# Second attention layer of a two-layer kernel reordered into 64 slots, one for each batch and quad of heads

**Trace summary.** The page is one execution under the profiler, slowest core; times in us unless marked ns, Lnnn a source line. Parts: engine busy times, 40 slices in busy tenths (PEclk is TensorE's granted clock), DMA queues, the critical chain, the costliest instruction groups (busy, mean ns, idle before and its releaser), DMA issues. The chain is left out here.

```text
span 1417.6 us, 23337 instructions
## 1 busy us (share of the span) xinstructions
PE 1313.3 (93%) x8306; PEld 1154.2 (81%) x8306; DVE 877.1 (62%) x1975; ACT 767.7 (54%) x2113; POOL 457.4 (32%) x436
## 2 busy tenths in 40 slices
PE   3899999999999699999999889999999997898998
PEld 2688888888888578888888768888797886788986
DVE  4688888888887567434332534565556556666647
ACT  4577777777777343322322555565555564434542
POOL 1365465455556233000000012222322323363430
PEclk8899999999999989999999989999999999999999
DMA  6000000000001300200000200000100024013334
GB/s 244 8 1 1 9 1 0 7 0 0 0 0 31 65 1 31 89 1 0 0 1 1 68 9 1 8 1 1 38 1 12 20 83 119 13 61 102 121 108 143
DMA packets 42627, 49.65 MB, mean 35 GB/s; under 512 B 13696, under 2 KB 35145, under 8 KB 41770
## 3 DMA queue, kind: packets, MB, share of 16 engines
q1 hardware_dynamic: 38746, 38.07, 8.9%
q0 software_dynamic: 3792, 10.40, 2.0%
HBM read 35.97 MB, written 12.49 MB: 34 GB/s over the span
## 5 line engine op out<-in xcount | busy, mean ns | idle before, releaser
L855 POOL TENSOR_TENSOR probs_a<-probs_a,rden_a 128x512 f32<-128x512 f32 x128 | 133.8, 1046 | 376.4 <-DVE rden_a L814 376.4
L96 PE MATMUL bank<-wvo_hi,pc_hi_a 128*128 128x256 f32 x512 | 150.5, 294 | 1.9 <-DVE pc_lo_a L821 1.9
L98 PE MATMUL bank<-wvo_hi,pc_lo_a 128*128 128x256 f32 x512 | 143.2, 280 | 0.0
L97 PE MATMUL bank<-wvo_lo,pc_hi_a 128*128 128x256 f32 x512 | 143.2, 280 | 0.0
L1209 ACT ACTIVATE act_g_f<-bank 128x512 f32<-128x512 f32 x64 | 38.2, 597 | 188.5 <-PE bank L98 188.5
L1266 DVE TENSOR_TENSOR hid_f<-act_g_f,bank 128x512 f32<-128x512 f32 x64 | 44.0, 688 | 142.6 <-ACT act_g_f L1209 142.6
L821 DVE TENSOR_TENSOR pc_lo_a<-bank,pc_hi_a 128x512 fp32r<-128x512 f32 x128 | 87.9, 686 | 69.9 <-ACT pc_hi_a L741 69.8
L741 ACT ACTIVATE pc_hi_a<-bank 128x512 fp32r<-128x512 f32 x128 | 76.6, 599 | 96.7 <-PE bank L98 93.5
L733 ACT ACTIVATE probs_a<-bank,nbias_a,q_r_a 128x128 f32<-128x128 f32 x256 | 114.5, 474 | 21.5 <-DVE nbias_a L808 21.5
L817 DVE TENSOR_TENSOR pt_lo_a<-bank,pt_hi_a 128x512 fp32r<-128x512 f32 x128 | 87.7, 685 | 57.2 <-ACT pt_hi_a L738 56.9
L738 ACT ACTIVATE pt_hi_a<-bank 128x512 fp32r<-128x512 f32 x128 | 76.4, 597 | 66.9 <-PE bank L660 66.1
(11 more groups left out here) (295 smaller groups left out, 4042.9 us busy)
## 6 DMA issues: line engine op xcount, KB each, us to landing
xs_raw_f<-rows_in SPq DMA_DIRECT2D x39, 129.0 KB
q_raw_p<-in_L_xattn_Wq SPq DMA_DIRECT2D x4, 1024.0 KB, 8.5
y_tok_f<-rows_out SPq DMA_DIRECT2D x4, 1024.0 KB, 9.1
we_raw<-in_L_ffn_We_gate_up SPq DMA_DIRECT2D x2, 1408.0 KB, 11.4
o_raw_p<-in_L_xattn_Wo SPq DMA_DIRECT2D x1, 2048.0 KB, 10.3
x_sb<-in_x SPq DMA_DIRECT2D x4, 512.0 KB, 13.8
ctx_raw_a<-in_ctx SPq DMA_DIRECT2D x8, 256.0 KB, 2.9
o_early<-in_L_xattn_Wo SPq DMA_DIRECT2D x1, 2048.0 KB, 14.2
```

The costliest lines, as they stand in the source:

```text
L96: nc.tensor.matmul(out, w[0], x[0], start=start, stop=False)
L97: nc.tensor.matmul(out, w[0], x[1], start=False, stop=False)
L98: return nc.tensor.matmul(out, w[1], x[0], start=False, stop=stop)
L855: nc.gpsimd.tensor_tensor(probs[:, i % 2, :, :], probs[:, i % 2, :, :], scale, ALU.mult).then_inc(sem("probs_scaled"), 1)
```

**Old kernel.**

| | before |
|---|---|
| median of three runs | 1421.8 us |
| the profiled execution: time / span | 1419.4 / 1417.6 us |
| TensorE matmul busy | 1313.3 us (93%) |
| VectorE busy | 877.1 us (62%) |
| ScalarE busy | 767.7 us (54%) |
| GpSimd busy | 457.4 us (32%) |
| mean granted TensorE clock | 0.976 |
| first and last score product of the second attention | 826.2 and 1172.7 us |

**Computes.**

```python
x = x + tanh(g_xattn[0]) * xattn0(layernorm(x), ctx)      # 16 heads of 128, q and k normalised
x = x + tanh(g_ffn[0])   * ffn0(layernorm(x))             # 4-bit weights, gelu
x = x + tanh(g_xattn[1]) * xattn1(layernorm(x), ctx, key_mask)
x = x + tanh(g_ffn[1])   * ffn1(layernorm(x))             # shared expert + top 2 of 8 routed experts

def xattn1(t, ctx, mask):      # t (16,128,256), ctx (16,128,128), 16 heads, 8 kv heads
    q = t @ Wq ; k = repeat(ctx @ Wk, 2) ; v = repeat(ctx @ Wv, 2)
    s = where(mask, q @ k.T / sqrt(128), -inf)
    return softmax(s) @ v @ Wo

def ffn1(t):
    probs = softmax(t @ W_router.T) ; weights, experts = top_k(probs, 2)
    return sigmoid(t @ W_sgate.T) * shared(t) + sum(weights * expert(t))
```

**Change tried.** The second attention gets one flat list of steps. One slot stands for one batch and quad: T, Th, Tl, then W of the quad before, the rest of the exponentials of the next unit (EX), S of the unit after it, R and Rp of the next unit, Sm, C, Ch, Cl, the first exponential of the unit two ahead (EA), and one projection Q. The layer norm is cut into statistics of one batch (LA), moments (LM) and the scaling of one batch (LB); the norm of the routing likewise (NA, NM, NB); PL is in two; the masking of the context (CM) is apart from its split (CN). These pieces are put into given slots. The epilogue E of a group moves from the third to the fourth unit of the next group's first quad; VectorE meets it right after Tl of that unit and waits there for the last head's W. The scatter of group 2 goes into the routed feed-forward. The key mask is still a product of TensorE, and every product and every elementwise operation is kept.

```diff
+        for b in range(GB):
+            self.batch_statistics(m, b)
+        self.moments(dve, m)
+
+    def batch_statistics(self, m, b):
+        self.nc.vector.bn_stats(self.bn[:, b, :], flat(self.core.x[:, bass.ds(m * GB + b, 1), :])).then_inc(self.stats_ready, 1)
+
+    def moments(self, dve, m):
...
+    def normalise_batch(self, dve, m, b, xn, ready):
+        if b == 0:
+            dve.wait_ge(self.rstd_ready, m + 1)
+        last = self.nc.vector.tensor_scalar(xn[:, b, :], flat(self.core.x[:, bass.ds(m * GB + b, 1), :]), self.mv[:, 0, b:b + 1],
+                                            self.rstd[:, b:b + 1], ALU.subtract, ALU.mult)
+        if b == GB - 1:
+            last.then_inc(ready, 1)
...
-        X0 X1 NX0 NX1 EX0 S1 Sm1 Q0 R0 Rp0 Qc0 EX1 W0 LNA0 NA0 RQ0 Q1 R1 Rp1 W1 T0 S2 Th0 Tl0 RT0 RQ1 W2 C0 T1 W3 S3 Sm2 Qc1 EX2 R2 Rp2
-        Th1 Tl1 Ch0 Cl0 RK0 RL0 C1 Sm3 E0 T2 E1 Ch1 Cl1 Th2 Tl2 PL0 EX3 Q2 Q3 R3 Rp3 SC0 SC1 Qc2 LNB0 NB0 RS0 Qc3 C2 Ch2 Cl2 T3 Th3 Tl3
-        S4 Sm4 C3 SC2 SC3 Ch3 Cl3 CN0"""
...
-def final_quad():
-
-
-    text = """
-        EX0 S1 Sm1 R0 Rp0 EX1 W0 RQ0 R1 Rp1 T0 S2 Th0 Tl0 RQ1 W1 C0 Sm2 T1 S3 Ch0 Cl0 EX2 R2 Rp2 Th1 Tl1 RK0 W2 C1 Sm3 T2
-        Ch1 Cl1 EX3 Th2 Tl2 R3 Rp3 PL0 SC0 SC1 W3 C2 T3 Ch2 Cl2 SH0 Th3 Tl3 WB0 SH1 C3 WB1 XF0 Ch3 Cl3 SH2 WB2 XF1 SC2 SC3
-        SH3 WB3 E0 SH4 SH5 E1"""
-    return [(word[:-1], int(word[-1]), NQ if word[:-1] in ("SH", "XF", "WB", "E") else NQ - 1) for word in text.split()]
...
+def second_order():
+    early = {(0, 0): "LA0", (0, 1): "LA1", (0, 2): "PL0", (0, 3): "E0 E1", (1, 0): "NA0", (1, 1): "NA1", (1, 2): "LB0", (1, 3): "LB1", (2, 0): "LB2",
+             (2, 1): "LB3", (2, 2): "X0 X1", (3, 1): "CM0"}
+    late = {(0, 0): "RQ1", (0, 1): "RK0 LA2 LA3", (0, 2): "PL1", (0, 3): "SC0", (1, 0): "LM0 SC1", (1, 1): "NA2 NA3 SC2", (1, 2): "NM0 SC3",
+            (1, 3): "NB0 NB1", (2, 0): "NB2 NB3", (2, 1): "NX0 NX1", (2, 3): "RT0 RL0", (3, 1): "RS0", (3, 2): "RQ0", (3, 3): "CN0"}
+    early_last = {(0, 2): "PL0", (0, 3): "E0 E1", (1, 0): "NA0", (1, 1): "NA3"}
+    late_last = {(0, 0): "RQ1", (0, 1): "RK0", (0, 2): "PL1", (0, 3): "SC0", (1, 0): "NA1 NA2 SC1", (1, 1): "NM0 SC2", (1, 2): "NB0 NB1 SC3",
+                 (1, 3): "NB2 NB3", (2, 0): "NX0 NX1", (2, 1): "RT0 RL0", (2, 2): "RS0", (2, 3): "RQ0"}
+    final = """
+        T0 Th0 Tl0 W0 EX1 S2 R1 Rp1 Sm2 C0 Ch0 Cl0 EA2 RQ1
+        T1 Th1 Tl1 W1 EX2 S3 R2 Rp2 Sm3 SH0 C1 Ch1 Cl1 EA3 RK0
+        T2 Th2 Tl2 PL0 W2 EX3 R3 Rp3 SH1 C2 Ch2 Cl2 SH2 XF0 WB0
+        T3 Th3 Tl3 W3 SH3 WB1 C3 Ch3 Cl3 WB2 SH4 XF1 WB3 SH5 PL1 E0 E1"""
+    order = []
+    def heads(names, i, k):
+        group, j = divmod(k + i // GB - 1, NQ)
+        if k + i // GB < G * NQ:
+            order.extend((group, name, i % GB, j + 1) for name in names.split())
+    def project(i, k):
+        group, j = divmod(k - 1, NQ)
+        if k < G * NQ:
+            order.extend((group, name, i, j) for name in ("Q", "Qc"))
+    def beside(words, g, routed):
+        for word in words.split():
+            name, i = word[:-1], int(word[-1])
+            if name in ROUTE:
+                if routed >= 0:
+                    order.append((routed + 1, name, i, NQ - 1))
+            elif name in NEXT:
+                if g + 1 < G:
+                    order.append((g, name, i, NQ - 1))
+            elif g:
+                order.append((g - 1, name, i, NQ))
+    beside("LB0 LB1 LB2 LB3 X0 X1", -1, -1)
+    for i in range(GB):
+        project(i, 0)
+    heads("S Sm EA EX", 0, 0)
+    heads("S Sm EA", 1, 0)
+    beside("CM0 CN0", -1, -1)
+    order.append((0, "SR", 0, NQ - 1))
+    heads("R Rp", 0, 0)
+    project(0, 1)
+    project(1, 1)
+    for k in range(G * NQ - 1):
+        g, q = divmod(k, NQ)
+        routed = g - 1 if q else g - 2
+        for i in range(GB):
+            ahead, behind = ((early_last, late_last) if g == G - 1 else (early, late))
+            heads("T Th Tl", i, k)
+            beside(ahead.get((q, i), ""), g, routed)
+            if k:
+                heads("W", i, k)
+            heads("EX", i + 1, k)
+            heads("S", i + 2, k)
+            heads("R Rp", i + 1, k)
+            heads("Sm", i + 2, k)
+            heads("C Ch Cl", i, k)
+            beside(" ".join(w for w in behind.get((q, i), "").split() if w[:-1] != "SC"), g, routed)
+            beside(" ".join(w for w in behind.get((q, i), "").split() if w[:-1] == "SC"), g, g - 2)
+            heads("EA", i + 2, k)
+            project(*((i + 2, k + 1) if i < 2 else (i - 2, k + 2)))
+    for word in final.split():
+        name, i = word.rstrip("0123456789"), int(word[-1])
+        if name in ROUTE:
+            order.append((G - 1, name, i, NQ - 1))
+        elif name in ("SH", "XF", "WB", "E"):
+            order.append((G - 1, name, i, NQ))
+        else:
+            heads(name, i, G * NQ - 1)
+    return order
...
-                    elif name == "EX":
+                    elif name in ("EX", "EA"):
                         act.wait_ge(sem("bias_ready"), nth(4, m, i))
-                        for h in range(QH):
+                        for h in range(QH) if L == 0 else range(1) if name == "EA" else range(1, QH):
                             scale = q_r[:, j % 2, i, h:h + 1] if L == 0 else root
                             last = nc.scalar.activation(probs[:, i % 2, h, :], s_bank[i % 2][:, h * P:(h + 1) * P], ACT.Exp,
                                                         bias=nbias[:, i % 2, h:h + 1], scale=scale, accum_out=den[:, i % 2, h:h + 1])
-                        last.then_inc(sem("exp_done"), 1)
+                        if name == "EX":
+                            last.then_inc(sem("exp_done"), 1)
...
+                    elif name == "LA":
+                        norm.batch_statistics(m, i)
+                    elif name == "LM":
+                        norm.moments(dve, m)
+                    elif name == "LB":
+                        norm.normalise_batch(dve, m, i, xn, sem("xn_ready"))
...
+                    elif name == "CM":
+                        dve.wait_ge(sem("ctx_loaded"), m * 16 + 16)
+                        mask = w["mask_col"][:, bass.ds(m * GB, GB)].unsqueeze(2).to_broadcast([P, GB, P])
+                        nc.vector.tensor_tensor(cm[:, :, :], ctx_raw[:, :, :], mask, ALU.mult).then_inc(sem("ctx_masked"), 1)
...
-        elif name == "PL":
+        elif name == "PL" and i == 0:
...
+        elif name == "PL":
             dve.wait_ge(self.released["RK"], m + 1)
...
-        0: ["NB 3", "SD 0", "SD 1", "SE 0", "SE 1"],
+        0: ["NB 3 0", "NB 3 1", "NB 3 2", "NB 3 3", "SD 0", "SD 1", "SC 2 0", "SC 2 1", "SC 2 2", "SC 2 3", "SE 0", "SE 1"],
...
```

More of the change, by code:

```diff
@@ L111, in statistics @@
     def statistics(self, dve, m):
+        for b in range(GB):
[4 more added lines that the diff above has]
+    def moments(self, dve, m):
         nc, bn, mv = self.nc, self.bn, self.mv
-        for b in range(GB):
-            nc.vector.bn_stats(bn[:, b, :], flat(self.core.x[:, bass.ds(m * GB + b, 1), :])).then_inc(self.stats_ready, 1)
         mean_e, dev_e, mean_o, dev_o = (bn[:, :, k] for k in (1, 2, 4, 5))
@@ L134, in normalise @@
     def normalise(self, dve, m, xn, ready):
-        dve.wait_ge(self.rstd_ready, m + 1)
         for b in range(GB):
-            last = self.nc.vector.tensor_scalar(xn[:, b, :], flat(self.core.x[:, bass.ds(m * GB + b, 1), :]), self.mv[:, 0, b:b + 1],
-                                                self.rstd[:, b:b + 1], ALU.subtract, ALU.mult)
-        last.then_inc(ready, 1)
+            self.normalise_batch(dve, m, b, xn, ready)
+    def normalise_batch(self, dve, m, b, xn, ready):
[5 more added lines that the diff above has]
+            last.then_inc(ready, 1)
 def credit(name):
@@ L373, in _, with quad_order @@
                     nc.vector.tensor_tensor(w["k"][1][:, :], k_raw[:, :], f32(w["k"][0][:, :]), ALU.subtract)
-def quad_order(layer, j):
+def quad_order(j):
     text = """
@@ L400, in quad_order @@
         KH3 LNA0 KTc1 E0 QTc2 Ch2 E1 T3 KT2 Th3 KTc2 KT3 KTc3 Qp0 Qp1 Qp2 Cl2 QT3 Tl3 QTc3 LNB0 C3 Qr3 Ch3
-        CT1 Cl3 Qp3 CN0 S4 Sm4""" if layer == 0 else """
-        X0 X1 NX0 NX1 EX0 S1 Sm1 Q0 R0 Rp0 Qc0 EX1 W0 LNA0 NA0 RQ0 Q1 R1 Rp1 W1 T0 S2 Th0 Tl0 RT0 RQ1 W2 C0 T1 W3 S3 Sm2 Qc1 EX2 R2 Rp2
-        Th1 Tl1 Ch0 Cl0 RK0 RL0 C1 Sm3 E0 T2 E1 Ch1 Cl1 Th2 Tl2 PL0 EX3 Q2 Q3 R3 Rp3 SC0 SC1 Qc2 LNB0 NB0 RS0 Qc3 C2 Ch2 Cl2 T3 Th3 Tl3
-        S4 Sm4 C3 SC2 SC3 Ch3 Cl3 CN0"""
-    only = {"LNA": 2, "LNB": 2, "X": 3, "CT": 2, "CN": NQ - 1, "E": NQ, "NA": 1, "NB": 1, "NX": 2, "RT": 2, "RL": 2, "RS": 2,
-            "RQ": 3, "RK": 3, "PL": 3, "SC": 3}
+        CT1 Cl3 Qp3 CN0 S4 Sm4"""
+    only = {"LNA": 2, "LNB": 2, "X": 3, "CT": 2, "CN": NQ - 1, "E": NQ}
     order = []
@@ L412, in quad_order @@
     return order
-def final_quad():
-    text = """
-        EX0 S1 Sm1 R0 Rp0 EX1 W0 RQ0 R1 Rp1 T0 S2 Th0 Tl0 RQ1 W1 C0 Sm2 T1 S3 Ch0 Cl0 EX2 R2 Rp2 Th1 Tl1 RK0 W2 C1 Sm3 T2
```

(82 more changed lines are left out.)

**Forecast.** The prediction took TensorE to bound the second attention. It expected 6, 2 and 2 us of its waits back, 10 us in all, giving 1412 us, with a range of 1403 to 1423 us.

**Effect.** The kernel now needs 2.3% less time.

The kernel after takes 1391.01 us (median of four runs, 1388.02 to 1392.48) against 1422.8 us before (median of four runs, 1421.61 to 1424.03, one more than in the table of the kernel before). The ratio is 0.9774, with a 95% interval of 0.9754 to 0.9794: 31.8 us faster. The forecast was 1412 us, in a range of 1403 to 1423 us.

What follows compares the result with a forecast made beforehand.

Steps and rivals of the forecast that it cites:

- about 18 us can be had: Second attention, 786 to 1200 us: of some 23 us of named TensorE matmul waits, about 18 us could be recovered.
- the low half of the probabilities: Second attention: TensorE's waits for the low half of the transposed probabilities, 8.1 us, of which 6 expected back.
- the projected tokens: Second attention: TensorE's waits for the projected tokens, 3.6 us, of which 2 us were expected back.
- The shares taken of that room: Second attention: expected back 6 of 8.1 us, 2 of 6.2 us and 2 of 3.6 us, 10 us together.
- the scaled probabilities: Second attention: TensorE's waits for the scaled probabilities, 6.2 us, of which 2 us were expected back.
- the wait at the start: Start of the second attention: part of the 6.2 us not expected back, since nothing fills the gap there.
- The feed-forwards stay as they are: Outside the second attention: feed-forwards, first attention and clock were left as they are, with no gain counted.
- the wait at the block's boundary: Between 786 and 1200 us: one TensorE issue wait of 5.2 us that the change leaves alone.
- The way to the slower side: Second attention: VectorE held in the residual addition delays reciprocal and scaling; 6 us more, 1428 us; slower by over 0.2%: 0.18.

**Why the prediction missed.**

The forecast was 10 us less than before, 1412 us; the change brought 31.8 us (1422.8 to 1391.0 us). The direction and the place were right, the size was not.

**The main cause.** The products are the same, 8306 instructions before and after; they start later than they could less often. From the first to the last score product the second attention takes 325.2 us for 346.5 us, which is 21.3 of the 31.3 us of the profiled span. The largest part, 9.2 us, is the product with the context. Before, in the fourth unit of each quad (its fourth batch), only the score products stood between the transposes of the probabilities and that product, whose split operand takes longer than they do: it started 0.53 us late in most quads and 1.35 us late in two, and with the late starts of the first quad that makes 11.1 us. Every slot after has the output products of the quad before in that place as well, and the late starts fall to 1.9 us, all but 0.2 us of it in the first quad, where there are no such products yet. With these output products put ahead of the transposes in all units of the kernel after, the attention took 36.7 us more and the kernel 1434.3 us, slower than before; with them ahead in the fourth unit alone, 11.1 us more in the attention. With the output products moved one unit later in the kernel before and nothing else, the late starts of the product with the context fell from 11.1 to 3.1 us, the attention got 5.0 us shorter, and the kernel took 1417.7 us for 1423.2 us. So the place of the output products is shown from both sides; how the other 12 us of the attention divide is in part read from the traces alone.

**What stands beside it.** The transposes started 12.0 us late in sum before and 3.3 us after. The first one of the attention was 2.7 us late and is 0.4 us late now. Fifteen in the fourth units were 0.2 to 0.3 us late, 3.7 us in sum, because the scaling of their probabilities ended just ahead of them; in the new order the exponentials and the scaling run a slot ahead, and this is gone, though no run changed that alone. Two stood behind GpSimd's eight scatter issues, one each 1.27 us, and were 1.7 and 1.6 us late. The change has one batch (two issues) in a slot, and three transposes are still 0.7 us late behind them; with two batches in a slot the attention took 5.0 us more. The projection of the next queries started 4.1 us late before and 1.1 us after; three waits of 0.7 us for the low half of the projected tokens are gone. Norm and routing put back together from their pieces cost 5.2 us. These effects overlap, as the trial on the kernel before shows, where 3 us of 8 were given back, 2 of them at the two transposes behind the scatter, so they do not add up to 21.3 us exactly.

**The step "about 18 us can be had" failed.** It read the room from the view of waits: 8.1 us for the low half of the probabilities, 6.2 us for the scaled ones, 3.6 us for the projected tokens. That view counts only idle time after the modelled end of the matmul before, 0.28 us from its start for 128 or 256 columns and 0.39 us for 512, while the next matmul can start 0.03 to 0.23 us after it. A wait of 0.53 us shows as 0.28 us, and one of 0.2 us as next to nothing; the 3.7 us at the transposes of the fourth units stand in none of the three terms. By start-to-start distances the room between the first and the last score product was 29.4 us, not the 17.1 us of idle time, and 9.5 us of the gain came off TensorE's "busy" time. The weight loads tell it better: their share of that stretch rose from 83.9% (290.6 of 346.5 us) to 88.4% (287.4 of 325.2 us), so time without a weight load fell by 18.1 us while matmul idle time fell by 11.8 us. The Trainium skill, Perfetto Trace Analysis, section Identifying the Most-Contended Engine, says that matmul busy time is a poor measure of how near TensorE is to its peak, because pipelined matmuls look smaller in the trace, and names the busy share of weight loads as one of two better ones; the trace agrees that matmul busy time misleads, with these numbers.

**The shares taken of that room were too small for the first two.** Between 786 and 1200 us, by the view of waits, 6 of 8.1 us were forecast for the low half and 7.1 us came; 2 of 6.2 us for the scaled probabilities and 4.1 us came; 2 of 3.6 us for the projected tokens and 2.1 us came. The second was low because the wait at the start was written off as not to be had: it was 2.5 us, the longest of all, and is 0.2 us after. The two waits behind the scatter, 3.0 us before, stood in the same term; three of 0.55 us are left of them.

**"The feed-forwards stay as they are" failed in part.** The end of the attention got 4.9 us shorter (22.3 to 17.4 us; 2.0 us of it is the wait at the block's boundary, 5.2 to 3.2 us, which I held to be fixed, and 1.9 us are waits of the last products with the context, 2.3 to 0.4 us), and the first part of the routed feed-forward 4.2 us (86.5 to 82.3 us), again and again: every variant of the kernel after has 82.3 to 82.9 us there, but for the one with output products ahead in the fourth unit, where TensorE stood still for 7.8 us in one place (91.5 us), and the variant of the kernel before has 87.0 us. Two waits of TensorE, for the scaled tokens of the router and for the split behind them, fell from 3.2 to 1.0 us. In the kernel before, VectorE's four scalings took 2.75 us while GpSimd split expert weights, and 1.38 us after, where the scatter stands in that place. The trial that put the splits ahead of the scatter did not bring that overlap back (the splits came after the scalings; 82.7 us), so this reason is read from the trace and not tested, and where the other 2 us come from stays open.

**The way to the slower side** that I named was VectorE sitting in the residual addition while it waits for the last output product. It did not happen: in the kernel after VectorE is not idle before any of the six residual additions in this stretch. The waits of the transposes for the scaled probabilities are 2.1 us in all after, the longest 0.6 us, and the three longest stand behind scatter issues.

**What to carry to other kernels.**

For an engine whose matmuls are pipelined, read the room of a new order from start-to-start distances (or from the time without a weight load) and not from the view of waits, which showed 17.1 of 29.4 us here. Ask for every operand that leaves TensorE and comes back split how much other TensorE work stands between, and give each unit the same filler: one unit in four with too little cost most of 11 us. Work of a helper engine that comes in bursts (scatter issues on GpSimd) belongs one piece to a slot when that engine also stands on the chain to TensorE.

**What the runs showed of the hardware.**

- VectorE and GpSimd block each other more than their busy shares tell: a VectorE subtraction of 0.68 us took 7.55 us beside four GpSimd subtractions in a row (6.53 us), and TensorE stood for 7.84 us. In the kernel before and in the kernel after the same subtraction takes 4.4 us once, and ends 0.56 us after the last of five GpSimd subtractions in a row (6.21 us). The Trainium skill, SBUF — State Buffer, section Terms, says that the port pair which the two engines share is taken as an exclusive lock and the loser blocks in full; the trace fits that in these instances, whereas another such overlap stretched four VectorE instructions from 1.42 to 2.52 us only.
- In the stretch between the first and the last score product the granted clock of the kernel after is 1.00 throughout. Five times in these runs TensorE stood idle there for 2.5 to 2.8 us ahead of a transpose; in four of them the granted clock was then 0.50 to 0.51 (1.2 GHz) for 3.4 us, from about the end of the wait or up to 1.5 us later. With the stall of 7.84 us, which ended at 1204.8 us, it was 0.50 from 1200.5 to 1214.2 us.
- A float32 product stands in the trace as two instructions (256 score products of the program are 512). These, 128 columns each, start 0.11 us apart, those with 256 columns of the rounded type 0.11 us, those with 512 columns 0.23 us, at a granted clock of 1.00 (2.4 GHz). After a change from float32 to the rounded type the first product starts 0.03 us after the last float32 instruction and the next one about 0.09 us later than usual (0.31 for 0.23 us at 512 columns), so that the two distances together are as long as without a change (0.34 us); both kernels have 131 such changes between the first and the last score product.
- A scatter issue holds GpSimd for about 1 us and the next starts 1.27 us after it.
